# First stage of a graph and Mamba kernel: norm a tile later on ScalarE, one subtraction a tile on GpSimd

### What does this kernel compute?

```python
def stack(x, a, eps, W, b):              # for x and for x2
    ax = a @ x                           # (4096 x 4096) @ (4096 x 128)
    h = ax + (1.0 + eps[0]) * ax
    for i in range(3):
        h = relu(h @ W[i].T + b[i])
    return h
merged = concatenate((stack(x, ...), stack(x2, ...)), axis=1)
x1 = layernorm(x + merged @ Wm.T + bm)             # first stage
out = layernorm(x1 + gcn_and_mamba(x1, adj, ...))  # second stage
```

### What was edited?

From tile 1 on, GpSimd subtracts the low part of chunk 0 of each tile (`low_first`), with a semaphore of its own. TensorE puts the layers behind chunks 0, 2 and 4 and the merge behind chunk 6. VectorE takes the statistics of a tile two tiles later, after the transpose of chunk 1, and prepares variance plus epsilon and the negated mean itself. ScalarE applies the norm after chunk 3, with the inverse deviation as scale and a bias that GpSimd computes. The last two tiles' norms come after the loop.

```diff
+        def wait_low(eng, it, c):
+            if c < 0:
+                it, c = it - 1, c + CHUNKS
+            if isinstance(it, int) and it <= 0:
+                wait(eng, chunk_low, c + 1 if it == 0 else 0)
+            elif c == 0:
+                eng.wait_ge(low_by_pool, it)
+            else:
+                eng.wait_ge(chunk_low, (CHUNKS - 1) * it + c + 1)
...
 # GpSimd
             def norm(it):
-                pool.wait_ge(a_mean_var, it + 1)
-                nc.gpsimd.tensor_tensor(ve[:, :], mv[:, :, 1], eps_ln[:, :], ALU.add).then_inc(a_var_eps, 1)
                 pool.wait_ge(a_var_eps, it + 1)
                 nc.gpsimd.tensor_tensor(rs[:, :], ve[:, :], neg_half[:, :], ALU.pow).then_inc(a_inv_dev, 1)
-                pool.wait_ge(x1_normed, it + 1)
+                pool.wait_ge(a_inv_dev, it + 1)
+                nc.gpsimd.tensor_tensor(nb[:, :], mr[:, :], rs[:, :], ALU.mult).then_inc(a_mean_scaled, 1)
+                pool.wait_ge(x1_normed, RG * (it + 1))
...
+            def low_first(it):
+                n = CHUNKS * it
+                pool.wait_ge(chunk_high, n + 1)
+                pool.wait_ge(chunk_multiplied, n - 1)
+                nc.gpsimd.tensor_tensor(al[0][:, :], at[0][:, :, :].rearrange("p m t -> p (m t)"), ah[0][:, :], ALU.subtract)\
+                    .then_inc(low_by_pool, 1)
...
-            with pool.Fori(0, TILES - 1) as it:
-                norm(it)
-                load_res(it + 1, 0)
+            low_first(1)
+            low_first(2)
+            norm(0)
+            load_res(1, 0)
+            with pool.Fori(3, TILES) as it:
+                low_first(it)
+                norm(it - 2)
+                load_res(it - 1, 0)
...
 # ScalarE
+            def norm_apply(it):
+                act.wait_ge(a_mean_scaled, it + 1)
+                wait(act, x1_stored, 16 * it)
+                for q in range(RG):
+                    nc.scalar.activation(xn[:, q, :], ysum[:, q, :], ACT.Identity, bias=nb[:, q:q + 1], scale=rs[:, q:q + 1])\
+                        .then_inc(x1_normed, 1)
...
-                    if mlp and c in (2, 3, 4):
-                        layer(it - 1, c - 2)
+                    if mlp and c in (2, 4, 6):
+                        layer(it - 1, c // 2 - 1)
+                    if norm and c == 3:
+                        norm_apply(it - 2)
...
 # VectorE
             def norm_stats(it):
...
+                dve.wait_ge(a_mean_var, it + 1)
+                nc.vector.tensor_scalar(mr[:, :], mv[:, :, 0], -1.0, 0.0, ALU.mult, ALU.add)
+                nc.vector.tensor_scalar(ve[:, :], mv[:, :, 1], EPS, 0.0, ALU.add, ALU.add).then_inc(a_var_eps, 1)
-            def norm_apply(it):
...
-                    if c > 0:
+                    if c > 1 or c > 0 and not mlp:
                         lo(it, c - 1)
-                    elif mlp:
+                    elif c == 0 and mlp:
                         lo(it - 1, CHUNKS - 1)
...
-                    if mlp and c == 6:
-                        norm_stats(it - 1)
-                    if mlp and c == 7:
-                        norm_apply(it - 1)
+                    if norm and c == 1:
+                        norm_stats(it - 2)
...
 # TensorE
             def chunk(it, c):
                 n = CHUNKS * it + c
-                pe.wait_ge(chunk_low, n + 1)
+                wait_low(pe, it, c)
...
-                    if mlp and c < LAYERS:
-                        layer(it - 1, c)
-                    if mlp and c == LAYERS:
+                    if mlp and c in (0, 2, 4):
+                        layer(it - 1, c // 2)
+                    if mlp and c == 6:
                         merge(it - 1)
```

More of the change, by code:

```diff
@@ L185, in gnn_mamba @@
         chunk_stored = [sem(f"chunk_stored{k}") for k in range(2)]
-        chunk_high, chunk_low = sem("chunk_high"), sem("chunk_low")
+        chunk_high, chunk_low, low_by_pool = sem("chunk_high"), sem("chunk_low"), sem("low_by_pool")
         chunk_multiplied = sem("chunk_multiplied")
@@ L194, in gnn_mamba @@
         a_stats, a_mean_var = sem("a_stats"), sem("a_mean_var")
-        a_var_eps, a_inv_dev = sem("a_var_eps"), sem("a_inv_dev")
-        x1_normed, x1_stored, x_tile_in = sem("x1_normed"), sem("x1_stored"), sem("x_tile_in")
+        a_var_eps, a_inv_dev, a_mean_scaled = sem("a_var_eps"), sem("a_inv_dev"), sem("a_mean_scaled")
+        x1_normed, x1_stored, x_tile_in, x_last_in = sem("x1_normed"), sem("x1_stored"), sem("x_tile_in"), sem("x_last_in")
         small_prep = sem("small_prep")
@@ L436, in norm @@
                                mid[bass.ds(it * TILE, TILE), :].rearrange("(p m) d -> p (m d)", m=CH)).then_inc(x1_in, 16)
-            load_res(0, 0)
-            with pool.Fori(0, TILES - 1) as it:
-                norm(it)
-                load_res(it + 1, 0)
+            def low_first(it):
[4 more added lines that the diff above has]
+                    .then_inc(low_by_pool, 1)
+            load_res(0, 0)
+            low_first(1)
[6 more added lines that the diff above has]
+                load_res(it - 1, 0)
+            pool.dma_start(res[1][:, :, :], x[(TILES - 1) * TILE:, :].rearrange("(g p) d -> p g d", g=RG)).then_inc(x_last_in, 16)
+            norm(TILES - 2)
             pool.wait_ge(chunk_multiplied, TILES * CHUNKS)
@@ L538, in layer, with stage_a @@
                         .then_inc(layer_out, 1)
-            def stage_a(it, mlp):
+            def norm_apply(it):
[4 more added lines that the diff above has]
+                        .then_inc(x1_normed, 1)
+            def stage_a(it, mlp, norm):
                 for c in range(CHUNKS):
@@ L548, in stage_a @@
                         first(it - 1)
-                    if mlp and c in (2, 3, 4):
-                        layer(it - 1, c - 2)
+                    if mlp and c in (2, 4, 6):
+                        layer(it - 1, c // 2 - 1)
+                    if norm and c == 3:
+                        norm_apply(it - 2)
             x_hi(0)
-            stage_a(0, False)
+            stage_a(0, False, False)
             act.wait_ge(weights_in, 16 * WLOADS)
@@ L563, in _ @@
                                          scale=conv_w_sb[:, h, k:k + 1]).then_inc(w_in_tapped, 1)
-            with act.Fori(1, TILES - 1) as it:
-                stage_a(it, True)
-            stage_a(TILES - 1, True)
-            first(TILES - 1)
-            for l in range(LAYERS):
-                layer(TILES - 1, l)
+            stage_a(1, True, False)
+            stage_a(2, True, True)
+            with act.Fori(3, TILES - 1) as it:
+                stage_a(it, True, True)
+            stage_a(TILES - 1, True, True)
+            first(TILES - 1)
+            layer(TILES - 1, 0)
+            norm_apply(TILES - 2)
+            layer(TILES - 1, 1)
+            layer(TILES - 1, 2)
+            norm_apply(TILES - 1)
             act.preload_act_table_set("natural_log_exp_and_others")
@@ L762, in transpose @@
                 else:
-                    wait(dve, chunk_low, n - 1)
+                    wait_low(dve, it, c - 2)
                     if not (isinstance(it, int) and it == 0):
@@ L782, in norm_stats @@
             def norm_stats(it):
+                last_one = isinstance(it, int) and it == TILES - 1
                 dve.wait_ge(stacks_merged, it + 1)
+                wait(dve, x1_normed, RG * it)
                 nc.vector.tensor_tensor(ysum[:, :, :], mrg, bm_sb[:, :].unsqueeze(1).to_broadcast([P, RG, D]), ALU.add)\
@@ L786, in norm_stats @@
                 dve.wait_ge(bm_added, it + 1)
-                dve.wait_ge(x_tile_in, 16 * it + 16)
-                nc.vector.tensor_tensor(ysum[:, :, :], ysum[:, :, :], res[0][:, :, :], ALU.add).then_inc(x_added, 1)
+                if last_one:
+                    dve.wait_ge(x_last_in, 16)
+                else:
+                    dve.wait_ge(x_tile_in, 16 * it + 16)
+                nc.vector.tensor_tensor(ysum[:, :, :], ysum[:, :, :], res[1 if last_one else 0][:, :, :], ALU.add).then_inc(x_added, 1)
                 dve.wait_ge(x_added, it + 1)
@@ L827, in _ @@
                     .then_inc(weights_T_ready, 1)
-            with dve.Fori(1, TILES) as it:
-                stage_a(it, True)
+            stage_a(1, True, False)
+            stage_a(2, True, True)
+            with dve.Fori(3, TILES) as it:
+                stage_a(it, True, True)
             transpose(TILES, 0)
@@ L832, in _ @@
             transpose(TILES, 1)
+            norm_stats(TILES - 2)
             for h in range(H):
@@ L837, in _ @@
             norm_stats(TILES - 1)
-            norm_apply(TILES - 1)
             for c in range(3, CHUNKS):
                 transpose(TILES, c)
-            dve.wait_ge(x1_normed, TILES)
+            dve.wait_ge(x1_normed, RG * TILES)
             dve.sem_inc(engines_through, 1)
```

### What did one profiled run look like?

How to read it: one execution, slowest core, us unless ns; L and a number is a source line. 1 busy time by engine, 2 the same in 40 slices (tenths; PEclk the granted TensorE clock), 3 DMA queues, 4 the chain that set the end, 5 groups by cost and what they waited for, 6 DMA issues and landing times. The chain is left out here.

```text
span 1171.5 us, 13291 instructions
## 1 busy us (share of the span) xinstructions
PE 1000.2 (85%) x4162; PEld 691.5 (59%) x4162; DVE 1053.3 (90%) x864; ACT 514.9 (44%) x914; POOL 336.1 (29%) x207
## 2 busy tenths in 40 slices
PE   2789999999999999999988979889889798684565
PEld 1567776767777777444645646546556465463454
DVE  5899999999999998723999999999999999999994
ACT  3334334333334332225555655636456446565331
POOL 5100101000000001002354273463642734627340
PEclk9999999999999999999998989999989899895766
DMA  9989999999999999846444253253441542101100
GB/s 260 250 176 323 319 319 335 321 327 316 340 301 348 303 334 285 163 179 260 155 168 152 79 198 144 85 194 138 158 166 55 197 143 73 37 20 54 36 10 10
DMA packets 190907, 226.37 MB, mean 193 GB/s; under 512 B 8624, under 2 KB 164336, under 8 KB 176528
## 3 DMA queue, kind: packets, MB, share of 16 engines
q1 hardware_dynamic: 107008, 165.69, 44.2%
q10 hardware_dynamic: 80768, 52.70, 18.1%
q0 software_dynamic: 3088, 7.47, 2.3%
HBM read 162.66 MB, written 63.18 MB: 193 GB/s over the span
## 5 line engine op out<-in xcount | busy, mean ns | idle before, releaser
L771 DVE STREAM_TRANSPOSE at<-rows 128x1024 f32<-128x1024 f32 x136 | 267.2, 2005 | 24.9 <-DMA rows<-in_adj 14.2
L976 PE MATMUL yT<-ah,xh 128*128 128x512 f32 x512 | 214.4, 419 | 52.9 <-DVE al L779 52.9
L484 POOL TENSOR_TENSOR dBuP<-dtu,b_sb 128x1024 f32<-128x1024 f32 x64 | 167.2, 2613 | 256.8 <-DVE hs L912 193.8
L525 ACT ACTIVATE ah<-at 128x2048 fp32r<-128x2048 f32 x64 | 122.4, 1913 | 241.3 <-PE yT L976 231.1
L1063 PE MATMUL bank<-adjc,xm 128*128 128x512 f32 x448 | 213.6, 606 | 0.8 <-ACT axT L589 0.8
L976 PE MATMUL yT<-al,xh 128*128 128x512 f32 x512 | 202.0, 394 | 0.0
L976 PE MATMUL yT<-ah,xl 128*128 128x512 f32 x512 | 201.9, 394 | 0.0
L1147 PE MATMUL yT<-ident,pr 128*128 128x128 f32 x1024 | 159.3, 309 | 23.5 <-DVE pr L919 23.4
L912 DVE TENSOR_TENSOR_SCAN hs<-dA,zero,dBuP 128x1026 f32<-128x1026 f32 x64 | 166.3, 2598 | 8.4 <-ACT dA L678 8.4
L678 ACT ACTIVATE dA<-dt,A_sb 128x512 f32<-128x512 f32 x256 | 169.5, 713 | 9.2 <-POOL dt L465 6.5
L1147 PEld LDWEIGHTS yT<-ident,pr 128*128 128x128 f32 x1024 | 141.4, 162 | 48.8 <-DVE pr L919 33.2
(11 more groups left out here) (147 smaller groups left out, 1027.1 us busy)
## 6 DMA issues: line engine op xcount, KB each, us to landing
adjT<-at SPq DMA_DIRECT2D x56, 1024.0 KB, 7.7
adjc<-adjT SPq DMA_DIRECT2D x56, 1024.0 KB, 5.1
rows<-in_adj SPq DMA_DIRECT2D x152, 256.0 KB, 8.6
rows<-in_adj ACTq DMA_DIRECT2D x136, 256.0 KB, 8.7
b_sb<-b_dram ACTq DMA_DIRECT2D x32, 512.0 KB, 3.8
xm<-in_x SPq DMA_DIRECT2D x4, 512.0 KB, 15.3
xs<-in_L_gnn_x SPq DMA_DIRECT2D x4, 512.0 KB, 14.7
res<-in_x POOLq DMA_DIRECT2D x8, 256.0 KB, 7.6
```

Source lines behind the costliest of these rows:

```text
L484: nc.gpsimd.tensor_tensor(dBu(n, par)[:, :, 1:], dtu[par][:, :, :], b_sb[pair % 2][:, nB(n) % 2:nB(n) % 2 + 1, :].to_broadcast([P, H, TILE ...
L525: nc.scalar.activation(ah[c % 2][:, :], at[c % 2][:, :, :].rearrange("p m t -> p (m t)"), ACT.Copy)\
L771: last = nc.vector.transpose(dst.rearrange("p m (g i) -> p g m i", i=32), src.rearrange("p g (i m) -> p g m i", i=32))
L976: last = mm(acc[k][:, :], w[:, b, :], v[c % 2][:, cols], start=(b == 0 and j == 0), stop=(b == KB - 1 and j == 2))
```

### How fast was the old version?

| what | value |
|---|---|
| median of three runs | 1172.0 us |
| profiled execution, its own time | 1173.02 us |
| its span in the profile | 1171.5 us |
| VectorE (DVE) busy | 1053.3 us, 90% |
| TensorE (PE) busy | 1000.2 us, 85% |
| ScalarE (ACT) busy | 514.9 us, 44% |
| GpSimd (POOL) busy | 336.1 us, 29% |
| from 160 to 260 us: DVE, PE, ACT, POOL busy | 96.61, 94.92, 37.02, 6.69 us |
| from 160 to 260 us: granted TensorE clock, DMA | 1.00, 322 GB/s |

### What was predicted before the run?

The prediction took VectorE and TensorE to share the first stage's bound. It summed 13 us from the tiles plus 2 us at the stage's end, less 1 us in tile 1, to 14 us: 1158 us, between 1150 and 1167.

### What happened to the run time?

New time over old: 0.9859, so faster.

The changed kernel takes 1156.11 us (median of four runs, 1155.63 to 1156.64) against 1172.03 us before (four runs): 0.9859 of the time, 95% interval 0.9845 to 0.9874. That is 15.9 us less.

What follows compares the result with a forecast made beforehand.

Steps and rivals of the forecast that it cites:

- A tile of about 52 us, and not 51, because the two engines come so close: First stage: VectorE at about 50.9 us a tile, TensorE at 51.0, so about 52 us a tile was expected.
- VectorE's work falls to 50.9 us a tile: First stage: from 54.1 us, less a 2.25 us subtraction and 1.1 us normalization, plus 0.2 us for two tiny operations.
- Spreading the layers evens out the paces: First stage: layers in neighbouring chunks hold VectorE back and later make TensorE wait; spreading them evens this; no separate size.
- Less work on VectorE: First stage, each tile: VectorE loses one subtraction of 2.25 us and the normalization of 1.1 us.
- GpSimd's subtraction is ready just in time: Tile start: estimated 5.2 us, ready after 7.5 us, about as long as TensorE's merge and a whole chunk.
- The forecast's way to a slower end: GpSimd's subtraction needs 8 us or more, tiles take over 55 us, kernel about 1180 us; slower had chance 0.06.
- 2 us at the end of the stage: Before the last transposes VectorE no longer waits 1.42 us for GpSimd and normalizes for 1.11 us: 2 us saved.
- 1 us lost in tile 1: Tile 1 has no statistics to fill VectorE's wait for GpSimd, so about 1 us is lost.
- 2 us in six to seven tiles: First stage: 2 us saved a tile in six to seven tiles, 13 us.

### Why was the prediction right?

The main cause: TensorE hardly waits any more for the low part of a chunk that VectorE subtracts. In a stretch of 300 us of the first stage this wait fell from 15.1 to 1.2 us, and all of TensorE's idle time from 15.1 to 5.8, at a granted clock of 1.00 both times and with its own work a tile the same. A tile of 512 rows went from 54.2 to 52.4 us, which gives 9.1 us in tiles 2 to 6. Tile 1, which has no statistics any more, gives 4.0 us, and the end of the stage 2.2 us.

- **A tile of about 52 us, and not 51, because the two engines come so close.** The size was right: 1.8 us less a tile against 2 forecast. The reason was another. TensorE's work is 51.3 us a tile, where the forecast took 51.0; the rest of its idle time after the change is 4.6 us in 300 for its own last product at the end of each tile (0.8 us each), which the forecast didn't have, and 1.2 us for VectorE. So TensorE now sets the tile. With one addition of VectorE left out, 1.65 us of VectorE's time a tile, the kernel took 1152.9 us, not clearly less than 1156.1, and a tile was only 0.4 us shorter.
- **VectorE's work falls to 50.9 us a tile.** It came to 50.8, but by luck, since two errors cancel: the forecast began with the whole tile of 54.1 us, in which VectorE was busy for 52.5, and it left out that GpSimd's subtraction holds up an addition of the statistics, 1.92 us instead of 0.69.
- **Spreading the layers evens out the paces.** It does, but the forecast gave it no price of its own. With the layers back behind three neighbouring chunks the kernel took 1162.2 us, 6.0 us more. With the spread layers and late statistics alone, both pieces of work still on VectorE, it took 1166.9 us.
- **Less work on VectorE.** To this order the subtraction's move alone adds 2.5 us of gain (1164.4) and the norm's move alone 2.9 (1164.0), and both together 10.8. The norm's gain alone lies at the end of the stage (2.8 us); a tile is 0.03 us shorter with the norm's move, 0.58 with the subtraction's and 1.33 with both. Of the 0.72 us between the sum and both, 0.46 can be the held-up addition: it takes 2.38 us with the norm on VectorE, so that of the 2.25 us saved only 0.56 are won, and 1.92 after the change. The rest stays open. With the norm alone moved, VectorE waits 6.3 us in 300 for the stores of chunks against 1.7, but with both moved it waits 5.6 us for them too.
- **GpSimd's subtraction is ready just in time.** It takes 4.63 us, not 5.2, and ends about 1.2 us before TensorE goes on. It has no more room than that: done twice, the kernel took 1195.5 us, 5.6 us more in each of seven tiles. TensorE then waited 4.5 us a tile instead of 1.0, and its granted clock was 0.50, 1.2 GHz, for 3 to 5 us after each of these waits, which costs about 2 us more by my estimate from the spacing of its products (0.42 us instead of 0.23). The forecast's way to a slower end, 1180 us with 8 us or more on GpSimd, was real; it had no price for the clock.
- **2 us at the end of the stage.** Measured 2.15 us: VectorE goes from the statistics to the last transposes without the wait of 1.42 us and the normalization of 1.11 us.
- **The step that failed: 1 us lost in tile 1.** Tile 1 got 3.95 us shorter. The wait for GpSimd was there, 1.62 us, but the forecast took the missing statistics only as work that would have filled this wait, and not as work saved: tile 1 loses its statistics and its norm altogether. With both pieces of work still on VectorE and only the order changed, tile 1 took 50.0 us instead of 53.8. With everything a tile later, the statistics of the tile before last run at the end of the stage, where VectorE had waited 2.99 us for TensorE.

That the forecast came so near, 14 us against 15.9, is partly luck. For 2 us in six to seven tiles it had 13 us, and tiles 2 to 7 gave 9.05 + 0.66 = 9.7; for tile 1 it had 1 us lost, and 3.95 were won. The two errors, 3.3 us too much and 5.0 too little, partly cancel.

### What carries over to other kernels?

When two engines share a bound, look at the idle time of each and at its order, not only at the sum of work: here two moves of work gave 2.5 and 2.9 us alone and 10.8 together, and the same work with three layers in a row was 6 us slower. Work that moves to a third engine has to be charged for what it holds up on the first: an instruction that ran beside it took up to 2.6 us instead of 0.7. And work that is delayed by one round leaves the first round and lands behind the last one; see what the engine is waiting for there.

### What did the runs show of the hardware?

A VectorE addition with both operands in SBUF waits while GpSimd subtracts. From the timeline of the kernel after:

```profile
185.26 4.62 POOL L453 TENSOR_TENSOR al<-at,ah 128x2048 fp32r<-128x2048 f32 x1 [21.62 <-ACT ah L550]
185.60 1.99 DVE L810 STREAM_TRANSPOSE at<-rows 128x1024 f32<-128x1024 f32 x1
187.50 0.67 DVE L825 TENSOR_TENSOR ysum<-bank,bm_sb 128x512 f32<-128x512 f32 x1
188.29 2.15 DVE L832 TENSOR_TENSOR ysum<-ysum,res 128x512 f32<-128x512 f32 x1
190.47 0.87 DVE L835 BATCH_NORM_STATS2 stats<-ysum 128x6 f32<-128x128 f32 x4
```

GpSimd is done at 189.88. The addition ends at 190.44, 0.56 us later. In the six tiles from 110 to 410 us it ends 0.54 to 0.56 us after GpSimd, however early it started: it took 2.15 us here and 1.53 where it started 0.98 us before GpSimd's end. So it doesn't run slower beside GpSimd, it waits. The transpose (one operand) and the first addition (one operand in PSUM) beside the same subtraction take their usual time. With GpSimd's subtraction done twice, a scaling of 128x4 elements was caught too; it took 2.98 us instead of 0.17, to the end of the second subtraction:

```profile
259.32 4.84 POOL L457 TENSOR_TENSOR al<-at,ah 128x2048 fp32r<-128x2048 f32 x1
...
261.21 2.98 DVE L847 TENSOR_SCALAR mr<-mv 128x4 f32<-128x4 f32 x1
```

The Trainium skill, page "SBUF — State Buffer", section "Who interferes with whom", says that VectorE and GpSimd share one pair of ports, that a VectorE instruction with two SBUF inputs or in a two-port mode needs it, and that whoever comes second waits for the other's whole instruction. The numbers of the additions agree. The scaling has one such input; that it ran in a two-port mode no run shows.
